# Edge tiles in chains of four instead of pairs, with a scatter that waits for the tile two ahead

## The diff under test

Tiles form chains of four: each of the first three is carried into the next, so a chain has three carries instead of two. A scatter waits for the landing of the tile two before it; the first of a chain waits for both tiles before it. Landings count on two semaphores, one for even and one for odd tiles. Gathers and scatters alternate on POOL, where a pair's two gathers went ahead of its two scatters. Every tile but the first is compared with the tile before it in pass A (one comparison per tile instead of one per pair, the multiply that makes the key for three tiles at once), and the targets are made two steps later. To make room, layer 2's spread of destinations for layer 3 is made from three small buffers instead of a 128x512 diagonal.

```diff
@@ scatter
-                if t > 0 and t % PAIR == 0:
-                    pool.wait_ge(added, 16 * (ep.number * ET + t))
+                if t % CHAIN != 1 and t >= PAIR:
+                    pool.wait_ge(landed[t % PAIR], 16 * (ep.number * PAIRS + t // PAIR))
+                if t % CHAIN == 0 and t > 0:
+                    pool.wait_ge(landed[1], 16 * (ep.number * PAIRS + t // PAIR))
...
-            def scatter_pairs(ep, table, width, sums, sum_width, first):
-                for t in range(0, ET, PAIR):
-                    for u in range(t, t + PAIR):
-                        if u + LEAD < ET:
-                            gather(ep, u + LEAD, table, width)
+            def scatter_all(ep, table, width, sums, sum_width, first):
+                for t in range(ET):
+                    if t + LEAD < ET:
+                        gather(ep, t + LEAD, table, width)
                     if t == 0:
                         first()
-                    for u in range(t, t + PAIR):
-                        scatter(ep, u, sums, sum_width)
+                    scatter(ep, t, sums, sum_width)
@@ ScalarE, edge_step
-                    wait(sc, added, 16 * (ep.number * ET + t - MS + PAIR - (k - 1) % PAIR))
+                    if not isinstance(t, int) or t >= MS:
+                        parity = (k - 1) % PAIR
+                        sc.wait_ge(landed[parity], 16 * (ep.number * PAIRS + i * (U // PAIR)
+                                                         + (k - 1 - parity - MS) // PAIR + 1))
@@ VectorE, pass A
-            def cross(i, k):
-                if k in (5, 7):
-                    h = (k - 5) // 2
+            def keep(i, k):
+                if k in (4, 7):
+                    h = (k - 4) // 3
...
+                    v.scalar_tensor_tensor(out=keys[:, bass.ds(SG * n, SG)], in0=flag[:, 1, bass.ds(SG * n, SG)],
+                                           scalar=float(2 * ROWS), in1=rec[:, 1, bass.ds(SG * n, SG)],
+                                           op0=ALU.mult, op1=ALU.add).then_inc(pairs_kept, 1)
+            def cross(i, h, j):
...
+                v.tensor_scalar(crossed_rows[parity][:, bass.ds(before, 1), :].rearrange("p n j -> p (n j)"),
+                                psS[:, h, j * P:(j + 1) * P], keys[:, bass.ds(source, 1)], None,
+                                ALU.is_equal, ALU.add, accum_out=matches[:, bass.ds(source, 1)]).then_inc(crossed, 1)
+            def cross_rows(i, k):
+                if k in (0, 1) and weighing(i, -1):
+                    cross(i - 1, 1, k + 1)
+                for when, h, j in ((2, 0, 0), (5, 0, 1), (5, 1, 0), (6, 0, 2)):
+                    if k == when and weighing(i, 0) and not (isinstance(i, int) and i == 1 and h + j == 0):
+                        cross(i, h, j)
...
-                if pp is A and isinstance(i, int) and i == LAST and k == 0:
+                if pp is A and isinstance(i, int) and i == LAST and k == 2:
@@ VectorE, edge_step
-                if ep is not Fp and k % PAIR == 0 and inside(i * U + k, ep.tiles):
-                    n = i * (U // PAIR) + k // PAIR
-                    if not isinstance(n, int) or n >= PAIR:
-                        v.wait_ge(product, ep.tile0 + PAIR * (n - 1))
-                    v.tensor_scalar(mix[:, k // PAIR % 2, :],
+                if ep is not Fp and 0 <= k < U and k % CHAIN != CHAIN - 1 and inside(i * U + k, ep.tiles):
+                    wait(v, product, ep.tile0 + i * U + k if not isinstance(i, int) or i * U + k > 0 else 0)
+                    v.tensor_scalar(mix[:, (k + 1) % 2, :],
...
@@ TensorE, edge_step
-                             carry if k % PAIR == 1 else None)
+                             carry if k % CHAIN else None)
...
-                    pe.matmul(psS[:, h, :], ones[:, :], diag4.rearrange("p t j -> p (t j)"),
-                              start=True, stop=True).then_inc(dense_pe, 1)
+                    for j in range(GROUP):
+                        last = pe.matmul(psS[:, h, j * P:(j + 1) * P], staged4[:, h, j:j + 1].to_broadcast([P, P]),
+                                         ident[:, :], start=True, stop=True)
+                    last.then_inc(dense_pe, 1)
@@ VectorE, compare_groups
-                    v.tensor_tensor(diag4, ident[:, :].unsqueeze(1).to_broadcast([P, GROUP, P]), dst, ALU.mult)\
+                    v.tensor_copy(staged4[:, h, :], edge_f[:, 1, bass.ds(g * GROUP, GROUP)])\
                      .then_inc(dense_diag, 1)
```

More of the change, by code:

```diff
@@ L135, in gnn_kernel @@
     PAIRS = ET // PAIR
+    CHAIN = 4
+    CARRIES = ET // CHAIN * (CHAIN - 1)
     assert NP * NT == N and EP * EC == E and NP <= P and EP <= P and N + P <= ROWS
@@ L206, in gnn_kernel @@
         iota = sb("iota", [P, P], F32)
-        iota_nt = sb("iota_nt", [P, P], F32)
-        iota1 = sb("iota1", [P, P], F32)
+        iotas = sb("iotas", [P, 2, P], F32)
+        iota_nt, iota1 = iotas[:, 0, :], iotas[:, 1, :]
         spare_i = sb("spare_i", [P, 1], I32)
@@ L299, in gnn_kernel @@
         pool_turn = sem("pool_turn")
+        landed = [sem(f"landed{q}") for q in range(PAIR)]
         added = sem("added")
@@ L361, in gnn_kernel @@
         assert low_at_word + SG * P <= MS * WIDE
-        diag4 = edge_ring[:, 0:GROUP * P].rearrange("p (t j) -> p t j", t=GROUP)
+        staged4 = norm_sum.rearrange("p q g -> p (q g)")[:, 0:(U // GROUP) * GROUP].rearrange("p (h j) -> p h j", h=(U // GROUP))
         low4 = edge_ring[:, low_at_word:low_at_word + GROUP * P // 2].bitcast(F16)\
             .rearrange("p (t j) -> p t j", t=GROUP)
[L366 to L369, removed]
+        of_groups = iotas.rearrange("p n j -> p (n j)")
+        block_counts = of_groups[:, 0:4 * EC].rearrange("p (g q b) -> p g q b", q=GROUP, b=GROUP)
+        earlier_count = of_groups[:, 4 * EC:5 * EC]
+        target2 = of_groups[:, 5 * EC:6 * EC]
+        assert 6 * EC <= 2 * P
         index2_at = low_at_word + GROUP * P // 2
@@ L372, in gnn_kernel @@
         crossed_at = low_at_word + SG * P
[L373 to L377, removed]
+        crossed_rows = [edge_ring[:, at:at + PAIRS * P // 4].bitcast(U8).rearrange("p (n j) -> p n j", n=PAIRS)
+                        for at in (crossed_at, 0)]
+        keys = flag[:, 0, :]
+        matches = counts.rearrange("p f r -> p (f r)")
+        assert 6 * R == ET and PAIRS * P // 4 <= 2 * SG * P and index2_at + 2 * EC <= crossed_at
         assert crossed_at + PAIRS * P // 4 <= MS * WIDE
@@ L536, in _ @@
                 for c in range(KC):
-                    hold(added, 16 * PAIR * (KC * b + c + 1))
+                    hold(landed[1], 16 * (KC * b + c + 1))
                     sp.dma_start(basis[:, bass.ds(b, 1), c, :],
@@ L557, in _ @@
                 load_c_other(0, s)
-            sp.wait_ge(added, 16 * ET)
+            for q in range(PAIR):
+                sp.wait_ge(landed[q], 16 * PAIRS)
             for s in range(XS):
@@ L582, in load_z @@
                 load_z_other(i, s)
-            sp.wait_ge(added, 16 * 2 * ET)
+            for q in range(PAIR):
+                sp.wait_ge(landed[q], 16 * 2 * PAIRS)
             for s in range(len(Z.x)):
-                sp.wait_ge(added, 16 * (2 * ET + GROUP * (s + 1)))
+                sp.wait_ge(added, 16 * GROUP * (s + 1))
                 load_z_table(0, s)
-            sp.wait_ge(added, 16 * (2 * ET + EC))
+            sp.wait_ge(added, 16 * EC)
             for s in range(len(Z.x)):
@@ L643, in scatter, with all_landed @@
                 pool.wait_ge(evac_s, ep.evac0 + t + 1)
-                if t > 0 and t % PAIR == 0:
-                    pool.wait_ge(added, 16 * (ep.number * ET + t))
+                if t % CHAIN != 1 and t >= PAIR:
+                    pool.wait_ge(landed[t % PAIR], 16 * (ep.number * PAIRS + t // PAIR))
+                if t % CHAIN == 0 and t > 0:
+                    pool.wait_ge(landed[1], 16 * (ep.number * PAIRS + t // PAIR))
                 pool.indirect_dma_start(sums, bass.IndirectOffsetOnAxis(ap=ep.index[:, t, 1:2], axis=0),
-                                        msgs[:, t % MS, 0:sum_width], None, compute_op=ALU.add).then_inc(added, 16)
-            def scatter_pairs(ep, table, width, sums, sum_width, first):
-                for t in range(0, ET, PAIR):
-                    for u in range(t, t + PAIR):
-                        if u + LEAD < ET:
-                            gather(ep, u + LEAD, table, width)
+                                        msgs[:, t % MS, 0:sum_width], None, compute_op=ALU.add)\
+                    .then_inc(landed[t % PAIR], 16)
+            def scatter_all(ep, table, width, sums, sum_width, first):
+                for t in range(ET):
+                    if t + LEAD < ET:
+                        gather(ep, t + LEAD, table, width)
                     if t == 0:
                         first()
-                    for u in range(t, t + PAIR):
-                        scatter(ep, u, sums, sum_width)
+                    scatter(ep, t, sums, sum_width)
```

(81 more changed lines are left out.)

## The program it belongs to

```python
def _rel_graph_conv(h, src, dst, etypes, norm, basis, comp, bias, loop_w, apply_relu):
    hb = jnp.einsum('nd,bdo->bno', h, basis)
    coef = comp[etypes]
    m = coef[:, 0, None] * hb[0][src]
    for b in range(1, basis.shape[0]):
        m = m + coef[:, b, None] * hb[b][src]
    m = m * norm[:, None]
    agg = jax.ops.segment_sum(m, dst, num_segments=n)
    out = agg + bias + h @ loop_w
    ...
h = jnp.maximum(_layernorm(x, axis=-1), 0.0)
x = x + _L0_gnn_ref(h, src, dst, edge_type_8, edge_weight, ...)   # two such layers
h = jnp.maximum(_layernorm(x, axis=-1), 0.0)
x = x + _L1_gnn_ref(h, edge_index, L1_gnn_W, L1_gnn_b)            # a third layer
```

## Where the time went without the edit

| | before |
|---|---|
| median of 3 runs | 1389.09 us (1387.96 to 1394.23) |
| profiled execution, its own time | 1389.81 us |
| its span | 1388.0 us |
| PE busy | 1207.5 us (87%) |
| DVE busy | 972.7 us (70%) |
| ACT busy | 832.8 us (60%) |
| POOL busy | 908.5 us (65%) |
| chain that ended last | PE 37%, DMA 22%, issue 15%, POOL 9%, DVE 8%, ACT 6% |

### Profiler output for the unedited kernel

The page is one execution under the profiler, slowest core; times in us unless marked ns, Lnnn a source line. Parts: engine busy times, 40 slices in busy tenths (PEclk is TensorE's granted clock), DMA queues, the critical chain, the costliest instruction groups (busy, mean ns, idle before and its releaser), DMA issues.

```text
span 1388.0 us, 26024 instructions
## 1 busy us (share of the span) xinstructions
PE 1207.5 (87%) x6396; PEld 629.9 (45%) x6397; DVE 972.7 (70%) x2099; ACT 832.8 (60%) x1401; POOL 908.5 (65%) x725
## 2 busy tenths in 40 slices
PE   5999999979999849999999999997456639999997
PEld 4655555535444415555545444443122215555553
DVE  8798888876877515878876566663566627777774
ACT  3577787747666512444443455553456528888885
POOL 0076777746667553777777566664588748888886
PEclk9999999999999979999999999999576669999999
DMA  8777677677888765787878577776599966888872
GB/s 278 253 234 231 227 243 230 227 258 132 167 162 181 125 126 181 235 260 234 253 241 259 144 134 126 122 127 85 115 197 202 188 169 192 263 263 257 255 250 89
DMA packets 120986, 274.80 MB, mean 198 GB/s; under 512 B 12944, under 2 KB 12944, under 8 KB 120926
## 3 DMA queue, kind: packets, MB, share of 16 engines
q1 hardware_dynamic: 90462, 202.50, 45.7%
q0 software_dynamic: 30464, 71.58, 29.2%
HBM read 152.37 MB, written 121.66 MB: 197 GB/s over the span
## 4 chain that ended last, share of the span: by engine, by line
PE 37%; DMA 22%; issue 15%; POOL 9%; DVE 8%; ACT 6%; SPq 1%; DVEq 1%; POOLq 0%; ACTq 0%
PE psZ L1480 29%; DMA acc<-edge_ring,index 14%; PE psT L1518 4%; DMA acc<-oring 4%; POOL acc L646 4%; POOL acc L783 3%; DMA xring<-acc,edge_ring 2%; DVE edge_ring L1265 2%; ACT edge_ring L946 1%; DVE flag L1143 1%; PE psS L1468 1%; SPq L463 1%; DVE oring L1339 1%; ACT actT L838 1%; POOL combined L671 1%
## 5 line engine op out<-in xcount | busy, mean ns | idle before, releaser
L1480 PE MATMUL psZ<-node_w,actT 128*128 128x512 f16 x2880 | 663.6, 380 | 10.8 <-DVE actT L1295 5.9
L1480 PEld LDWEIGHTS psZ<-node_w,actT 128*128 128x128 f16 x2880 | 280.4, 98 | 305.9 <-DVE actT L1295 12.1
L838 ACT ACTIVATE actT<-psT 128x512 f16<-128x512 f32 x336 | 199.5, 594 | 256.0 <-PE psT L1518 233.6
L1298 DVE TENSOR_TENSOR actT<-psT,actT 128x512 f16<-128x512 f32 x256 | 176.6, 690 | 208.7 <-ACT actT L838 207.6
L1480 PE MATMUL psZ<-rel_w,actT 128*128 x1152 | 267.3, 382 | 13.8 <-issue 6.9
L646 POOL DMA_INDIRECT acc<-edge_ring,index x96 | 158.0, 1646 | 147.6 <-ACT edge_ring L946 98.7
L1480 PEld LDWEIGHTS psZ<-rel_w,actT 128*128 128x128 f16 x1152 | 111.5, 98 | 133.3 <-issue 24.9
L946 ACT ACTIVATE edge_ring<-psZ 128x512 f32<-128x512 f32 x96 | 57.3, 597 | 141.4 <-DMA acc<-edge_ring,index 65.0
L1592 PE MATMUL psZ<-combined,basis 128*128 128x512 f16 x160 | 61.5, 560 | 57.1 <-DVE combined L1391 41.1
L1295 DVE SCALAR_TENSOR_TENSOR actT<-psT,actT 128x512 f16<-128x512 f32 x80 | 54.9, 686 | 66.7 <-ACT actT L838 65.9
L747 POOL TENSOR_TENSOR gring<-gring,bias 128x1024 f32<-128x1024 f32 x40 | 95.3, 2383 | 3.9 <-issue 3.7
(11 more groups left out here) (181 smaller groups left out, 2094.7 us busy)
## 6 DMA issues: line engine op xcount, KB each, us to landing
rel_w<-acc SPq DMA_DIRECT2D x60, 516.0 KB, 4.1
acc<-zeros SPq DMA_DIRECT2D x41, 516.0 KB, 4.8
acc<-oring SPq DMA_DIRECT2D x40, 516.0 KB, 5.4
acc<-oring SPq DMA_DIRECT2D x40, 512.0 KB, 2.8
xring<-acc SPq DMA_DIRECT2D x40, 512.0 KB
xring<-in_x SPq DMA_DIRECT2D x40, 448.0 KB
gring<-in_x SPq DMA_DIRECT2D x40, 448.0 KB
gring<-acc SPq DMA_DIRECT2D x20, 516.0 KB, 5.2
```

The source lines that it names most:

```text
L838: sc.activation(actT[:, k % 2, 0, :], psT[:, k % 2, :], ACT.Relu if pp is C else ACT.Copy)\
L1298: ins = v.tensor_tensor(actT[:, s, 1, :], psT[:, s, :], actT[:, s, 0, :], ALU.subtract)
L1480: last = pe.matmul(psZ[:, k % ZS, :], actT[:, s, part, c * P:(c + 1) * P], weights(half, c), start=(c == 0 and part == 0 and half == 0), s ...
```

## Timing with the edit

Change in run time: -1.5%.

The changed kernel takes 1368.2 us (1366.67 to 1373.28, 4 runs) against 1390.02 us (1387.96 to 1394.23, 4 runs) of the kernel before: ratio 0.985, 95% interval 0.9833 to 0.9867, so 21.8 us less. In a later series on chip 4 the same two kernels took 1364.07 and 1379.29 us, ratio 0.9895 (0.988 to 0.9909). The gain there is 15.2 us. Which chip the first series ran on is not known.

A forecast was written before the change was run, and what follows sets the result against it. POOL's order of scatters and gathers was taken to bound the edge passes: 16.0 us per four-tile chain against 16.4, about 0.4 us saved, 5 us per layer, 10 us for both, giving about 1380 us, between 1366 and 1395.

The forecast's parts named there:

- the sum: Along POOL in layers 1 and 2, a chain of four tiles takes 16.0 us, about 0.4 us less than two pairs.
- pass A "about even": In the first node pass VectorE loses one 0.95 us multiply per eight tiles and gains three comparisons, for about no change.
- three gathers in every chain: In the edge tiles of layers 1 and 2, POOL runs a gather of 1.32 us between every two scatters of four tiles.
- POOL's order sets it: In the scatter passes, POOL's alternating gathers and scatters set 16.0 us per four tiles; waiting on landings alone would give 15.8.
- The way to the other side: Carries make TensorE wait for ScalarE's evacuation at three tiles of four: 16.9 us a chain, 1401 us; slower by over 0.5%: 0.21.
- TensorE's slack: In layer 1 TensorE is busy 173.6 of 188 us; one more 1.02 us carry uses nearly all 1.2 us spare per chain.
- The later targets: After the first node pass, targets made later should still come behind the last weight subtraction; no size given.
- The spread for layer 3: In layer 2 the destinations' multiplication gets shorter and its VectorE preparation disappears, paying for the added carry; no separate size.

## Afterwards

### Why the prediction was right where it was, and wrong

The prediction was 1380 us, 10 us less than before, all of it from the scatters, 0.4 us in each of 24 chains of four tiles. The measured gain is 21.8 us. The main cause of the measured outcome is that the two scatter passes, B and D for the edges of layers 1 and 2, lost 7.9 and 7.7 us from their first to their last scatter, 15.5 of the 23.1 us between the profiled spans, and 8.4 of these lie in the last eight of a pass's 48 tiles, where POOL has no gathers left to issue. A second cause, which the prediction counted as nothing, is the first node pass (A), 7.5 us shorter. That 1368.2 us still lies in the range of 1366 to 1395 us that was given is in part luck: the sum had nothing of pass A's gain and, at 0.4 us a chain, 1.6 of these 8.4 us.

- **The step that failed: pass A "about even".** It was a balance of busy time on VectorE: one small multiply of 0.95 us less a round, three comparisons more. But the multiply's 0.95 us, half of 1.90 us for two, was hardly work: of the two the first took 1.83 us, to the end of the POOL instruction beside it, and the second 0.15. With three columns in one instruction in place of two instructions of one column it still took 1.85 us, ending within 0.02 us of the POOL instruction that ran beside it, and the kernel before with that alone stayed as it was (1.0009). Moved one step earlier, where the change also puts it, it took 0.68 us, and the kernel before with this alone was 12.3 us faster. VectorE's delay had reached TensorE: in the trace before, the two multiplies end at 187.37 us, the shift of the normalization follows at 188.61, ScalarE's normalization at 188.78, and TensorE's transposition at 189.65. From 90 to 250 us TensorE idled 5.2 us in the kernel before and not at all with the multiply moved. The Trainium skill ("SBUF — State Buffer", section "SBUF: two separate sides") states that a VectorE instruction with two SBUF inputs and a GpSimd instruction that reads SBUF take a shared pair of ports as an exclusive lock, which the one that starts first keeps for the whole instruction while the other blocks. The trace agrees: the multiply has both inputs in SBUF, and with 128x3 elements it took 1.85 us beside a POOL instruction and 0.15 us with none under way.
- **With the chains taken back to pairs and the rest of the change kept, the kernel was still 6.0 us faster than before.** So this gain is not the chains'. By the traces it lies in pass A, 266.6 us, against 275.4 us on the same chip with the multiplies merged and left in their place; the layer-3 spread and the two landing semaphores, kept as well, were not taken out alone. The changed kernel's round of eight tiles, 26.5 us, is longer than the 25.7 us of the earlier multiply alone, and TensorE idles 2.8 of 160 us there. VectorE is busy 146.2 of these 160 us against 138.7: the comparisons take 12.0 us where they took 6.3, and the shift of the normalization, which also has both inputs in SBUF, 26.2 where it took 18.1. Which of the two makes the round longer was not isolated.
- **The second term that was mis-sized: three gathers in every chain.** The sum of 16.0 us had three gathers of 1.32 us between the scatters of each chain. The last two of a pass's twelve chains have none, since gathers run eight tiles ahead. An estimate from the prediction's own terms (0.80 us from a landing to the next scatter, 5.48 from a scatter's start to its landing, 1.92 from one scatter to the next) is 0.80 + 5.48 + 0.80 + 1.92 + 5.48, 14.5 us for a chain without gathers, 1.9 less than two pairs. For the last eight tiles, to the last scatter's start, this makes 26.5 us with pairs and 22.7 with chains; measured were 27.8 and 22.9 us in B, 25.8 and 22.4 in D. That fits, but the gathers were not taken out by themselves. In the first ten chains the saving was 0.3 us each in B and 0.4 in D, as forecast, but with both sides longer: 16.3 us where 16.0 was added up, against 16.6 and 16.7 us for two pairs where 16.4 had been read from a single pair. That the difference fits is in part luck: on chip 4 the chains were 2.5 us longer over these tiles of both passes than the pairs of the kernel with the earlier multiply.
- **"POOL's order sets it" held for one of two limits.** With POOL's two gathers put ahead of its two scatters again and nothing else, B and D stayed at 184.9 and 186.6 us; with the carries left out alone, at 187.0 and 184.0; with both, they fell to 174.2 and 170.9. TensorE with its carries sets nearly the same pace as POOL's order, and in the changed kernel's D it has almost no idle time: 179.37 of 180 us busy. Leaving a carry out also leaves out its wait for the evacuation, so the two are not told apart.
- **The way to the other side, 16.9 us a chain, did not come.** The carries were to stretch a chain by making TensorE wait for ScalarE. They used up TensorE's slack but cost only 0.86 us each in the chain of waits, and a chain took 16.3 us.
- **Two smaller points.** The later targets were to stay behind the last weight subtraction. They came out a little after it: the first gather idles 1.3 us for them in the changed kernel, but starts 5.6 us earlier than before, at 284.65 us instead of 290.21. The spread for layer 3 got hardly shorter on TensorE, 1.0 us against 1.1 in the chain of waits before; only VectorE's preparation went.

### What to carry to other kernels

Before a small VectorE instruction is costed by its measured time, look whether it ends together with a POOL instruction: then its time is a wait, and its place in the step counts, not its number. When one limit is relaxed by less than expected from it, take away the next one too before blaming the memory: here two limits lay side by side, and neither undone alone shortened the passes by more than 1.3 us. Charge an engine's other work only where it is issued: here POOL's gathers were charged to every chain, and more than half of the scatters' gain lay in the few tiles that have none.

### What was not expected of the hardware

A multiply of 128x3 elements took 0.68 or 1.85 us by its place next to a POOL instruction of 2.37 us, and 0.15 us with none under way. Pairs of scatters took 187 to 193 us a pass from one trace to the next, on three occasions and with the same instructions on POOL, while chains with carries took 185 to 187 us in every trace. Why the pairs vary, and whether it is the chip, is not shown.
